# A causal attention and gated feed-forward block on eight cores: high key tiles weighed as tokens instead of values, nine transposes a head, and a reordered opening and end

## Chip, cores and metric

The kernel runs on the 8 cores of one Trainium2 chip. Cores 0 to 3 are one die, 4 to 7 the other. The metric is the device time in microseconds of the slowest core. Three runs of the kernel before took 395.08, 394.82 and 395.04 us, median 395.04.

## What is computed

Two sequences of 1024 tokens with 512 features pass through attention with 16 heads of 128 and then a feed-forward with 1365 hidden units and weights quantized to three values:

```python
x = x + layernorm(attn(layernorm(x)))   # q, k, v per head; softmax(q k^T / sqrt(128)) with a causal mask; sum over heads of z W_O
x = x + layernorm(ffn(layernorm(x)))    # w -> clip(round(w/s), -1, 1) * s, s = mean|w|; silu(x w1^T) * (x w3^T) w2^T
```

Everything is float32.

## The kernel before

Four cores share a sequence. Each core takes every fourth token as its 256 queries (two tiles of 128: tile 0 from the low 512 positions, tile 1 from the high 512) and computes keys and values of all 1024 tokens itself; nothing is exchanged between cores. Every float32 operand of a big product is split into a rounded high part and a rest, both float32r, and three products (`TERMS`) are summed. So each result in PSUM is copied by ScalarE to its high part (`_hi`) and then subtracted by VectorE to its low part (`_lo`). Raw weights are split likewise, the high part by ScalarE (L480, L485) and the low part by GpSimd (L407, L412).

The order of the work is written out by hand. `steps(h)` gives TensorE's order for head h: scores S (L885, three blocks of 128 x 512: tile 0 with the low keys, tile 1 with the low and with the high keys), the next head's keys K in two halves (L838) and queries Q (L850), transposes T of the probabilities (L893, three groups of four), Z, the weighing of the values (L917, L918), V, the values of the next pair of heads, in four parts of two token tiles each (L868), and O, the output product of this head (L932). `evacuations(h)` gives the order of VectorE and ScalarE. PSUM has eight banks: three `score`, two `tp`, and three `accum` that the rest takes in turn (`take_bank`, L828). The score reductions on VectorE (L689, L693, L697) give the row maxima, ScalarE takes the exponentials (L533), and VectorE adds each head's scaled output to `acc` (L753).

The feed-forward weights are cut to three values on VectorE in heads 7 to 13, 33 pieces of 128 x 512, each an `is_less` (L653) and a combining operation (L656); sums of their absolute values (L645) run in heads 1 to 5. `ROOM` says after which steps they stand. In the feed-forward, `FFN_STEPS` and `FFN_EVACUATIONS` order two up products (L1011), silu, gating (L776), transposes (L1025) and the down product (L1036). L989 is a product whose result is not used; eight and three of them stand in head 15. L946 is the same in the opening, nine times.

In the opening the token tiles come by DMA, are normalised (L599 on VectorE, L468 on ScalarE, statistics L592, the inverse root on GpSimd L395), transposed (L824) and split (L473, L604). The first values start as tiles come in. SyncE issues all loads from one queue in program order, each after the wait that frees its buffer.

Of the kernel before, what the change touches and what calls it, by code (L numbers as in the profile page):

```python
# [52 lines left out]

def steps(h):

    pair, part = h // 2 + 1, 2 * (h % 2)
# [8 lines left out]
    mean = [("M", 0, 0)] if h == MEANS else []  # L70
# [4 lines left out]


def evacuations(h, scalar=False):

    if h == HEADS - 1:
        before, keys = h - 1, ("K", h, 1)
        s, t, o = ([(kind, h, n) for n in range(3)] for kind in "STO")
        z, y = ([(kind, h, n) for n in range(QT)] for kind in "ZY")
        if scalar:

            order = [keys, s[0], ("Z", before, 0), t[0], ("Y", before, 0), z[0], y[0], s[1], s[2]]
        else:
            order = [s[0], keys, ("Z", before, 0), t[0], ("Y", before, 0), s[1], z[0], s[2], y[0]]
        return order + [("O", before, 0), o[0], ("O", before, 1), t[1], t[2], z[1], y[1], ("X", h, 0), o[1]]  # L90
    order = steps(h)
    first, keys = ("T", h, 0), ("K", h + 1, 0)
    order.remove(first)
    order.insert(order.index(keys), first)
# [1011 lines left out]
```

## Time and profile before

| | before |
|---|---|
| median of 3 runs, us | 395.04 (394.82 to 395.08) |
| span of the profiled execution, us | 392.2 (slowest of 8 cores, which lie at 389.3 to 392.2) |
| TensorE matmul busy, us | 369.9 (94%) |
| VectorE busy, us | 267.9 (68%) |
| ScalarE busy, us | 163.7 (42%) |
| GpSimd busy, us | 87.8 (22%) |
| chain that ended last, by engine | PE 67%, DVE 18%, ACT 9% |
| values, L868 | 768 matmuls, 105.3 us |
| cuts, L653 and L656 | 33 each, 34.9 and 30.9 us |
| mean granted TensorE clock, die 0 and 1 | 0.984 and 0.976 |

The profile is of one execution, taken on the slowest core (core 1). The span runs from the first to the last instruction, and the time of a run is longer by what lies around it. Durations of matmuls overlap, so the price of one in a row is the distance between starts.

### The profile page before, as it was taken

The numbers are of one execution on the slowest core, as the hardware profiler recorded it, in microseconds if no ns is written. First come the engines' busy times: TensorE is split into PE (matmuls) and PEld (weight loads), VectorE is DVE, ScalarE is ACT, GpSimd is POOL, SyncE is SP. The second block draws the span as 40 slices with busy tenths as digits, with TensorE's granted clock in tenths as the row PEclk, the third lists the DMA queues.
The fourth block names the chain that finished last, engine by engine and source line by source line (L and its number), as shares of the span: only waits on it lengthen the run. The fifth ranks groups of instructions, "written<-read, shape, count | busy, mean of one in ns | idle before, by whom it ended". The sixth has DMA issues, their size and how long they took to land.

```text
span 392.2 us, 5707 instructions; the slowest of 8 cores (389.3 to 392.2 us)
## 1 busy us (share of the span) xinstructions
PE 369.9 (94%) x2273; PEld 331.4 (85%) x2273; DVE 267.9 (68%) x487; ACT 163.7 (42%) x316; POOL 87.8 (22%) x65
## 2 busy tenths in 40 slices
PE   6999999999999999999799979999799999989994
PEld 5889989898989898988788869989688888868883
DVE  4643447776777675549679797887969797685235
ACT  3673536353535353435161632527061534442330
POOL 3643305030503050306012060304103030112001
PEclk9999999999999999999699998999899999999998
DMA  7579894122102220222003020030202010010001
GB/s 206 197 220 299 272 299 131 42 50 86 52 30 59 78 53 29 59 77 65 17 1 134 3 80 2 0 135 0 82 0 81 2 27 2 7 48 0 3 0 54
DMA packets 5915, 29.21 MB, mean 74 GB/s; under 512 B 640, under 2 KB 640, under 8 KB 5504
## 3 DMA queue, kind: packets, MB, share of 16 engines
q1 hardware_dynamic: 5888, 28.84, 24.0%
q8 instruction: 18, 0.29, 0.3%
q14 instruction: 9, 0.07, 0.1%
HBM read 28.31 MB, written 0.52 MB: 74 GB/s over the span
## 4 chain that ended last, share of the span: by engine, by line
PE 67%; DVE 18%; ACT 9%; issue 3%; DMA 2%; SPq 0%; POOLq 0%; POOL 0%; DVEq 0%
PE accum L868 18%; PE accum L838 16%; PE score L885 7%; DVE is_less L653 7%; PE accum L932 5%; PE score L1011 4%; DVE ternary L656 4%; PE accum L850 3%; PE accum L917 3%; ACT w_kqo L480 3%; PE accum L1036 3%; PE tp L893 3%; ACT pt_low L539 2%; PE accum L918 2%; DMA raw_v<-wv 2%
## 5 line engine op out<-in xcount | busy, mean ns | idle before, releaser
L407 POOL TENSOR_TENSOR w_kqo<-raw_kqo,w_kqo 128x1536 fp32r<-128x1536 f32 (+2 forms) x17 | 56.2, 3304 | 240.1 <-ACT w_kqo L480 240.1
L868 PE MATMUL accum<-w_v,tokens 128*128 128x256 f32 x768 | 105.3, 296 | 2.1 <-DVE tokens L604 2.1
L868 PEld LDWEIGHTS accum<-w_v,tokens 128*128 128x128 f32 x768 | 101.5, 203 | 3.6 <-DVE tokens L604 2.5
L838 PE MATMUL accum<-tokens,w_kqo 128*128 128x512 f32 x384 | 92.9, 391 | 0.0
L838 PEld LDWEIGHTS accum<-tokens,w_kqo 128*128 128x128 f32 x384 | 70.9, 188 | 14.1
L533 ACT ACTIVATE probs<-score,small 128x512 f32<-128x512 f32 x48 | 32.7, 685 | 44.7 <-DVE small L689 33.4
L490 ACT ACTIVATE values<-accum 128x512 fp32r<-128x512 f32 x32 | 19.0, 593 | 65.7 <-PE accum L868 65.7
L703 DVE TENSOR_TENSOR pt_low<-tp,pt_low 128x512 fp32r<-128x512 f32 x32 | 22.0, 687 | 35.0 <-ACT pt_low L539 35.0
L932 PE MATMUL accum<-w_kqo,zt 128*128 128x512 f32 x93 | 28.1, 412 | 11.0 <-ACT zt L549 11.0
L614 DVE TENSOR_TENSOR values<-accum,values 128x512 fp32r<-128x512 f32 x32 | 22.0, 686 | 23.3 <-ACT values L490 23.2
L885 PE MATMUL score<-keys,qt 128*128 128x512 f32 x144 | 35.7, 391 | 0.0
L653 DVE TENSOR_SCALAR is_less<-ternary_f,small 128x512 f32<-128x512 f32 x33 | 34.9, 1059 | 0.0
L885 PEld LDWEIGHTS score<-keys,qt 128*128 128x128 f32 x144 | 26.9, 188 | 5.8
L656 DVE SCALAR_TENSOR_TENSOR ternary<-ternary_f,small,is_less 128x512 fp32r<-128x512 f32 x33 | 30.9, 935 | 1.2
L614 DVE TENSOR_TENSOR keys<-accum,keys 128x512 fp32r<-128x512 f32 x32 | 21.8, 680 | 9.7 <-ACT keys L490 9.7
L932 PEld LDWEIGHTS accum<-w_kqo,zt 128*128 128x128 f32 x93 | 15.8, 194 | 14.7 <-ACT zt L549 12.6
L490 ACT ACTIVATE keys<-accum 128x512 fp32r<-128x512 f32 x32 | 19.1, 597 | 21.7 <-PE accum L838 21.7
L850 PE MATMUL accum<-tokens,w_kqo 128*128 128x256 f32 x192 | 26.7, 288 | 0.0
L480 ACT ACTIVATE w_kqo<-raw_kqo 128x1536 fp32r<-128x1536 f32 (+2 forms) x17 | 24.4, 1434 | 0.0
L850 PEld LDWEIGHTS accum<-tokens,w_kqo 128*128 128x128 f32 x192 | 23.9, 188 | 0.1
L753 DVE SCALAR_TENSOR_TENSOR acc<-accum,small,acc 128x512 f32<-128x512 f32 x30 | 22.3, 743 | 0.1
L645 DVE TENSOR_REDUCE small<-ternary_f 128x1 f32<-128x512 f32 x33 | 21.1, 674 | 0.0
(109 smaller groups left out, 495.5 us busy)
## 6 DMA issues: line engine op xcount, KB each, us to landing
raw_kqo<-wkqo SPq DMA_DIRECT2D x15, 768.0 KB, 4.9
ternary_f<-w SPq DMA_DIRECT2D x3, 2816.0 KB, 16.6
raw_v<-wv SPq DMA_DIRECT2D x8, 512.0 KB, 6.4
ternary_f<-x SPq DMA_DIRECT2D x8, 256.0 KB, 7.3
raw_kqo<-wkqo SPq DMA_DIRECT2D x1, 512.0 KB, 9.2
keys_f<-xq SPq DMA_DIRECT2D x1, 512.0 KB, 3.6
out<-values_f SPq DMA_DIRECT2D x2, 256.0 KB, 2.2
mask<-mask_in SPq DMA_DIRECT2D x1, 256.0 KB, 9.0
```

The costliest lines, as they stand in the source:

```text
L407: nc.gpsimd.tensor_tensor(w_kqo[:, n % 2, 1, first:last], raw_kqo[:, first:last], f32(w_kqo[:, n % 2, 0, first:last]), ALU.subtract).then_ ...
L480: nc.scalar.activation(w_kqo[:, n % 2, 0, first:last], raw_kqo[:, first:last], ACT.Copy).then_inc(s_kqo_hi, 1)
L490: nc.scalar.activation(hi, src, ACT.Copy, scale=SCALE if op[0] == "Q" else 1.0).then_inc(s_acc_hi, 1)
L533: nc.scalar.activation(probs[:, half_of(n)], score[n][:, :], ACT.Exp, bias=negmax[:, t:t + 1], scale=-1.0 if half == t else 1.0, accum_out ...
L614: nc.vector.tensor_tensor(lo, src, f32(hi), ALU.subtract).then_inc(s_acc_free, 1)
L653: nc.vector.tensor_scalar(is_less[:, k % 2, :], raw_tern[:, k, :], below[:, w:w + 1], None, ALU.is_lt).then_inc(s_less, 1)
L656: nc.vector.scalar_tensor_tensor(tern[:, k, :], raw_tern[:, k, :], above[:, w:w + 1], is_less[:, k % 2, :], ALU.is_gt, ALU.subtract).then_ ...
L838: ins = nc.tensor.matmul(bank(op)[:, :], w_kqo[:, head % 2, a, c * E:(c + 1) * E], xnt[:, b, c, half_of(half)], start=(c == 0 and n == 0), ...
L850: ins = nc.tensor.matmul(dst, w_kqo[:, head % 2, a, D + c * E:D + (c + 1) * E], own[:, b, c, :, 0:OWN], start=(c == 0 and n == 0), stop=(c ...
L868: ins = nc.tensor.matmul(bank(op)[:, k * 2 * E:(k + 1) * 2 * E], xnt[:, a, c, q_tile(2 * part + k)], w_v[:, pair % 2, b, c * 2 * E:(c + 1) ...
L885: ins = nc.tensor.matmul(score[tile + half][:, :], qt[:, a, q_tile(tile)], kt[:, b, half_of(half)], start=(n == 0), stop=(n == 2))
L932: ins = nc.tensor.matmul(bank(op)[:, :], z_place(op)[:, a, q_tile(t)], w_kqo[:, (h + 1) % 2, b, 2 * D:3 * D], start=(n == 0), stop=(n == 2))
```

## The change

For the low four key tiles of a sequence values are computed as before (two V parts a pair instead of four). For the high four, the tokens themselves are weighed: `weigh_tokens` multiplies the natural-layout tokens `x_rows` with the transposed probabilities of both heads of a pair at once, in four chunks of 128 features (Y), and `project_weighed` (W) multiplies the sums with the value weights, adding to the bank that Z left open.

Each query tile sees only a triangle of one group of key tiles. The low key tiles are stored in reverse order, so the two triangles (tile 0 with low keys, tile 1 with high keys) are disjoint by rows, and VectorE adds them into one (P, "pack", 384 columns). Nine transposes a head are left of twelve. They now wait for the pack.

`probs` is laid out by `PLACES`. Query tile 0 has its own small mask `mask_low`. K/Q weights and O weights are split and loaded apart (`kq`, `o`). GpSimd's order follows `scalar_steps`. VectorE, ScalarE and TensorE each have an order of their own, and banks are assigned by name. Sums of absolute values run in heads 1, 2, 3, 5 and 6; 22 cuts (w1, w3) run in heads 8 to 13, and the 11 of w2 in the feed-forward on a copy of w2 loaded again. The eleven unused products in head 15 are gone. In the opening, products with unused results stand 13 times and 5 times between, and the order of loads, norms and first products is new.

```diff
-WARM_UP = 9
-EARLY = (("V", 0, 0), ("V", 0, 1), ("K", 0, 0), ("V", 0, 2), ("K", 0, 1), ("Q", 0, 0), ("V", 0, 3))
+WARM_UP, BETWEEN = 13, 5
+PLACES = (HK * P, 2 * HK * P, 0)
+EARLY = (("V", 0, 0), ("V", 0, 1), ("K", 0, 0), ("Q", 0, 0), ("K", 0, 1))
+VECTOR_NORMS, SCALAR_NORMS = (0, 1, 2, 3, 6, 7), (4, 5)
+ABS_COUNT = {1: 6, 2: 8, 3: 8, 5: 5, 6: 6}
+MEANS = 7
+CUT_COUNT = {8: 4, 9: 4, 10: 4, 11: 3, 12: 4, 13: 3}
...
 def steps(h):
+    s, t = [("S", h, n) for n in range(QT)], [("T", h, n) for n in range(3)]
+    if h == LAST:
+        return [("O", h - 2, 0), s[0], s[1], ("O", h - 2, 1), ("Z", h - 1, 0), ("Z", h - 1, 1), t[0], t[1], t[2],
+                ("Z", h, 1), ("Z", h, 0), ("O", h - 1, 0), ("Y", h // 2, 0), ("O", h, 0),
+                *[("Y", h // 2, c) for c in range(1, C)], ("W", h - 1, 1), ("W", h, 1), ("O", h - 1, 1), ("X", h, 0),
+                ("O", h, 1)]
+    ahead = [*s, ("K", h + 1, 0), t[0], ("Q", h + 1, 0), t[1], t[2], ("K", h + 1, 1)]
...
+    if h % 2 == 0:
+        return ahead + [("Z", h, 0), ("V", pair + 1, 0)]
...
+    return ahead + [y[0], y[1], *mean, ("Z", h, 0), y[2], y[3], ("half V", pair + 1, 1), ("W", h - 1, 0), ("V", pair + 1, 1),
+                           ("W", h, 0), ("O", h - 1, 0), ("O", h - 1, 1)] + ([("O", h, 0), ("O", h, 1)] if h < LAST - 2 else [])
...
+def vector_steps(h):
+    s, t = [("S", h, n) for n in range(3)] + [("P", h, 0)], [("T", h, n) for n in range(3)]
...
+    order = [s[0], *before, *s[1:], t[0], ("K", h + 1, 0), t[1], ("Q", h + 1, 0), t[2]]
...
+ROOM = ({("S", 2): (4, 2), ("K", 1): (4, 2)},
+        {("S", 2): (4, 2), ("T", 2): (2, 0), ("Y", 3): (2, 1), ("W", 0): (0, 1)})
...
+                    elif op[0] == "P":
+                        dve.wait_ge(s_exp, 3 * h + 3)
+                        nc.vector.tensor_tensor(probs[:, HALF:2 * HALF - P], probs[:, P:HALF], probs[:, HALF:2 * HALF - P],
+                                                ALU.add).then_inc(s_pack, 1)
...
+            def split_sums(hi, lo, main, cross, free):
+                nc.vector.tensor_tensor(place, main, f32(hi), ALU.subtract).then_inc(s_rest, 1)
+                dve.wait_ge(s_rest, rests[0])
+                nc.vector.tensor_tensor(lo, cross, place, ALU.add).then_inc(free, 1)
...
             def transpose_probs(h, part):
-                pe.wait_ge(s_exp, 3 * h + part + 1)
+                if part == 0:
+                    pe.wait_ge(s_exp, 3 * h + 2)
+                    places = [PLACES[1] + j * P for j in range(HK)]
+                else:
+                    pe.wait_ge(s_pack, h + 1)
+                    places = [0] + [HALF + j * P for j in range(3)] if part == 1 else [2 * HALF - P]
...
+            def weigh_tokens(op):
+                if c == 0:
+                    pe.wait_ge(s_t_free, 3 * (2 * pair + 2))
+                    pe.wait_ge(s_rows, HK)
+                elif pair < PAIRS - 1 and c >= 2:
+                    pe.wait_ge(s_y_free, C * pair + c - 1)
...
+                for j in range(HK):
+                    first = OWN * j
+                    q = slice(j * ROWS + first, j * ROWS + P)
+                    nc.tensor.matmul(sums[:, :, first:P], x_rows[:, 0, j, q_tile(c)], p[:, :, q], start=(j == 0), stop=False)
+                    ins = nc.tensor.matmul(sums[:, 0:2, first:P], x_rows[:, 1, j, q_tile(c)], p[:, 0:2, q], start=False,
+                                           stop=(j == HK - 1))
...
+            def project_weighed(op):
+                pe.wait_ge(s_y_free, C * (pair + 1))
+                for c in range(C):
+                    nc.tensor.matmul(z, w_v[:, pair % 2, 0, cols], y_rows[:, c, lane], start=False, stop=False)
+                    ins = nc.tensor.matmul(z[:, 0], w_v[:, pair % 2, 1, cols], y_rows[:, c, lane, 0], start=False,
+                                           stop=(c == C - 1))
...
-            for _ in range(WARM_UP):
-                nc.tensor.matmul(accum[0][:, 0:P], identity[:, :], ones[:, :], start=True, stop=True)
+            keep_busy(WARM_UP)
             x_transpose(0)
             x_transpose(1)
-            for n in range(2, 6):
-                values(("V", 0, n // 2 - 1), [n % 2])
+            keep_busy(BETWEEN)
+            x_transpose(2)
+            x_transpose(3)
+            values(("V", 0, 0))
+            values(("V", 0, 1))
+            for n in range(4, KT):
                 x_transpose(n)
...
-FFN_EVACUATIONS = (("up", 0), ("up", 1), ("x", 1), ("up", 2), ("x1", 0), ("up", 3), ("g", 0), ("g", 1), ("x1", 1),
-                   ("up", 4), ("g", 2), ("up", 5), ("g", 3), ("g", 4), ("g", 5), ("down", 0), ("down", 1))
+FFN_EVACUATIONS = (("up", 0), ("cut", 2), ("up", 1), ("x", 1), ("cut", 1), ("up", 2), ("x1", 0), ("cut", 2), ("up", 3),
+                   ("g", 0), ("g", 1), ("x1", 1), ("cut", 2), ("up", 4), ("g", 2), ("cut", 2), ("up", 5), ("g", 3),
+                   ("cut", 2), ("g", 4), ("g", 5), ("down", 0), ("down", 1))
...
+            sp.wait_ge(s_acc, full(("Q", LAST, 0)))
+            for n, pieces in enumerate((slice(0, UPS * 2), slice(UPS * 2, MC))):
+                sp.dma_start(raw_w2t[:, pieces, :], w2[:, pieces, :]).then_inc(s_w2_again[n], 16)
```

## Rows read from the trace of the kernel before

**Rows 1.** Busy time of the engines, from the page (us, share, instructions)
```profile
PE 369.9 (94%) x2273; PEld 331.4 (85%) x2273; DVE 267.9 (68%) x487; ACT 163.7 (42%) x316; POOL 87.8 (22%) x65
```

**Rows 2.** Windows: us, busy time of each engine, granted clock, DMA share, GB/s
```profile
0.00:33.80 33.80, 29.45 (x183) 26.96 (x184) 16.59 (x33) 17.30 (x26) 17.15 (x30) 1.00 0.74 225
33.80:170.60 136.80, 136.80 (x894) 125.02 (x893) 87.88 (x177) 63.12 (x123) 31.61 (x10) 1.00 0.36 105
170.60:326.20 155.60, 144.58 (x891) 130.24 (x890) 126.47 (x205) 61.56 (x123) 32.11 (x10) 0.96 0.11 40
326.20:353.30 27.10, 25.64 (x146) 20.83 (x144) 20.15 (x46) 12.54 (x31) 2.93 (x5) 1.00 0.08 21
353.30:392.20 38.90, 33.44 (x166) 28.38 (x166) 16.84 (x29) 9.22 (x16) 3.97 (x10) 0.96 0.04 14
92.40:111.90 19.50, 19.50 (x129) 17.82 (x128) 14.40 (x27) 9.49 (x19) 5.87 (x2) 1.00 0.13 41
```

**Rows 3.** Waits of TensorE: us in total, times, longest
```profile
PE accum L932 <- ACT zt L549: 11.0, 7, 2.7
```

**Rows 4.** The two operations of a cut: ns min/median/max, first and last start
```profile
L653 DVE TENSOR_SCALAR is_less<-ternary_f,small x33: 471/481/3218, 180.1 to 325.1; 128x512 f32<-128x512 f32 x33
...
L656 DVE SCALAR_TENSOR_TENSOR ternary<-ternary_f,small,is_less x33: 750/752/2773, 183.3 to 325.6; 128x512 fp32r<-128x512 f32 x33
```

**Rows 5.** Timeline: start us, us, engine, line; GpSimd at 179, both engines at 105
```profile
179.49 3.49 POOL L407 TENSOR_TENSOR w_kqo<-raw_kqo,w_kqo 128x1536 fp32r<-128x1536 f32 x1 [16.05 <-ACT w_kqo L480]
...
104.75 2.41 POOL L412 TENSOR_TENSOR w_v<-raw_v,w_v 128x1024 fp32r<-128x1024 f32 x1
...
106.15 1.29 DVE L726 TENSOR_TENSOR zt<-z_sum,zt 128x256 fp32r<-128x256 f32 x1 [0.48 <-ACT zt L549]
```

**Rows 6.** Window after the wait in head 7
```profile
190.00:192.00 2.00, 2.00 (x10) 1.90 (x10) 1.96 (x5) 0.00 (x0) 0.00 (x0) 0.50 0.00 0
```

**Rows 7.** Timeline of TensorE in head 3, starts of its stages
```profile
92.36 2.21 PE L885 MATMUL score<-keys,qt 128*128 128x512 f32 x9
...
97.14 1.04 PE L893 MATMUL tp<-identity,probs 128*128 128x128 f32 x8
...
98.37 1.67 PE L850 MATMUL accum<-tokens,w_kqo 128*128 128x256 f32 x12
...
99.88 2.89 PE L838 MATMUL accum<-tokens,w_kqo 128*128 128x512 f32 x12
...
102.61 0.39 PE L917 MATMUL accum<-pt_low,values 128*128 128x512 f32 x1
...
102.95 0.37 PE L917 MATMUL accum<-pt_low,values 128*128 128x448 f32 x1
...
103.78 0.32 PE L917 MATMUL accum<-pt_high,values 128*128 128x256 f32 x1
...
104.64 3.12 PE L868 MATMUL accum<-w_v,tokens 128*128 128x256 f32 x24
...
107.59 0.86 PE L932 MATMUL accum<-w_kqo,zt 128*128 128x512 f32 x3
```

**Rows 8.** VectorE groups by shape: busy us, mean ns
```profile
L721 DVE TENSOR_TENSOR z_sum<-accum,z_cross 128x256 f32<-128x256 f32 x15 | 6.3, 422 | 5.9 <-ACT z_cross L545 5.9
...
L664 DVE TENSOR_TENSOR w_v<-raw_v,w_v 128x512 fp32r<-128x512 f32 x1 | 0.7, 693 | 1.2 <-ACT w_v L499 1.2
```

**Rows 9.** Timeline of head 3: last score reduction, last exponential, three sums
```profile
95.20 0.76 DVE L697 CUSTOM_DVE_ANT_0 score<-score,mask,small 128x512 f32<-128x512 f32 x1
...
96.73 0.68 ACT L533 ACTIVATE probs<-score,small 128x512 f32<-128x512 f32 x1
...
107.37 1.86 DVE L645 TENSOR_REDUCE small<-ternary_f 128x1 f32<-128x512 f32 x3
```

**Rows 10.** The opening: warm-up group by shape, and the first values in the timeline
```profile
L946 PE MATMUL accum<-ones,identity 128*128 128x128 f32 x18 | 4.2, 430 | 1.5 <-POOL identity L385 1.5
...
10.63 2.93 PE L868 MATMUL accum<-w_v,tokens 128*128 128x256 f32 x12 [2.13 <-DVE tokens L604]
```

More of the change, by code:

```diff
@@ L39 @@
 PIECES = 3 * MC
+CUTS = 2 * MC
 SCALE = float(E) ** -0.5
@@ L77, in evacuations @@
[L77 to L94, printed above, removed]
-    if h == HEADS - 2:
-        order.remove(("K", h + 1, 1))
-    more = {"Z": lambda op: [("Y", h, op[2])], "S": lambda op: [("S", h, 2)] if op[2] else []}
-    return [x for op in order for x in [op] + more.get(op[0], lambda op: [])(op)]
@@ L125, in ternary_pieces @@
 def ternary_pieces(h):
-    n, heads = h - TERN_FROM, TERN_TO - TERN_FROM
-    return range(n * PIECES // heads, (n + 1) * PIECES // heads) if 0 <= n < heads else ()
+    before = sum(CUT_COUNT[k] for k in CUT_COUNT if k < h)
+    return list(range(before, before + CUT_COUNT.get(h, 0)))
 def block_kernel(nc, x, xq, mask_in, wkqo, wv, w1, w3, w2, out):
@@ L803, in _ @@
                     x1_lo(i)
+                elif kind == "cut":
+                    for m in range(w2_cuts[0], w2_cuts[0] + i):
+                        if m in (0, 2 * UPS):
+                            dve.wait_ge(s_w2_again[m // (2 * UPS)], 16)
+                        ternary(CUTS + m)
+                    w2_cuts[0] += i
                 elif kind == "up":
@@ L889, in transpose_probs @@
             def transpose_probs(h, part):
-                pe.wait_ge(s_exp, 3 * h + part + 1)
-                for j in range(HK):
-                    ins = nc.tensor.transpose(tbank[part][:, j * P:(j + 1) * P],
-                                              probs[:, part * HALF + j * P:part * HALF + (j + 1) * P], identity[:, :])
+                if part < 2 and h and h % 2 == 0:
+                    pe.wait_ge(s_acc_free, done(("O", h - 2, part)))
+                elif h == LAST and part == 1:
+                    pe.wait_ge(s_acc_free, done(("O", h - 2, 1)))
@@ new lines, in weigh_values @@
+                cols, alone = z_cols(op), is_z(op)
+                for j in reversed(range(HK)):
+                    last = min(cols.stop, P + OWN * (j + 1))
+                    q, at = slice(cols.start, last), j * ROWS + P
+                    v, p = v_low[:, pair % 2], pt[:, :, lane, at + cols.start:at + last]
+                    col = j * 2 * E + lane * E
+                    nc.tensor.matmul(z_bank(op)[:, :, q], v[:, 0, col:col + E], p, start=(j == HK - 1), stop=False)
+                    ins = nc.tensor.matmul(z_bank(op)[:, 0, q], v[:, 1, col:col + E], p[:, 0], start=False,
+                                           stop=(alone and j == 0))
@@ L973, in _ @@
                         queries(op)
+                    elif op[0] == "half V":
+                        pe.wait_ge(s_v, op[1])
+                        values(("V", *op[1:]), [0])
+                    elif op[0] == "V" and op[2]:
+                        values(op, [1])
                     elif op[0] == "V":
```

675 lines of the change are left out of this document (424 added, 251 removed).

## Prediction

> **What bounds the kernel now.** I read the page first: TensorE is busy 94% of the span, VectorE 68% [rows 1]. Then the span in windows cut where each head's first score matmul starts, since an average hides stages. Five stages come out [rows 2]: the opening, 33.8 us; heads 0 to 6, 136.8 us, of which heads 1 to 6 take 19.5 us each with TensorE busy in all of it; heads 7 to 13, where the ternary weights are cut, 155.6 us (170.6 to 326.2), so 22.2 each; heads 14 and 15, 27.1 us (to 353.3); the feed-forward, 38.9 us. They add up to 392.2. The median of the runs is 395.04, so 2.8 us lie outside the span, and I leave them.
>
> Two different limits are in there. In heads 0 to 6 only fewer TensorE cycles help. In heads 7 to 13 it has no more to do than in the others, but each takes 2.7 us longer. The list of waits gives TensorE 11.0 us in 7 waits of the output matmuls (L932), one in each such head, the longest 2.7 us [rows 3]. Behind them stands VectorE: a cut is an is_less of 0.48 us and a tensor op of 0.75 us at the median, but the longest took 3.22 and 2.77 us [rows 4]. The long is_less starts at 180.1, and GpSimd's subtraction for the next weights starts at 179.49 and lasts 3.49 us, to 182.98 [rows 5]: the VectorE operation ends 0.3 us after it. A subtraction of two SBUF tiles (L726, 0.42 us by its like) took 1.29 us at 106.15, beside a GpSimd one that ended at 107.16 [rows 5]. The Trainium skill (SBUF — State Buffer, Who interferes with whom) says that the two engines share a pair of ports that one instruction holds to its end, and that a VectorE operation with two SBUF inputs waits for a GpSimd one that reads SBUF. The trace agrees with it in both rows. After the 2.7 us wait the granted clock stood at 0.50, the 1.2 GHz level, and V and O ran at half speed [rows 6]. So a held cut costs 2.7 us of waiting and then 1.5 to 3 us of slow matmuls in heads 7, 9 and 11, which take 24 to 25.2 us; heads 8, 10, 12 and 13 wait 0.7 each and take 20.5.
>
> **The change part by part: TensorE.** All prices are distances between starts in head 3 [rows 7]. Kept: scores, keys, queries, outputs.
> - Values: the two V parts of the high keys go for each pair, 2.95 us each (104.64 to 107.59): -5.90 a pair.
> - Weighing values runs over four key tiles, not eight. The first four tiles' matmuls (768 to 480 columns for main and small term) take 1.17 us (102.61 to 103.78), the other four 0.86 (to 104.64): -1.72 a pair.
> - Transposes: 12 take 1.23 us (97.14 to 98.37), so 9 take 0.92: -0.62 a pair.
> - Weighed tokens (new): per chunk four matmul couples of 768, 576, 384 and 192 columns. From the same rows 0.34 (102.61 to 102.95), 0.28 (a third of what follows to 103.78), and 0.215 for each small one (0.86 / 4): 1.04 a chunk, +4.16 a pair.
> - Projection (new): 8 couples of 384 columns: +1.72 a pair.
>
> Net -2.36, so a pair of heads costs 39.0 - 2.36 = 36.6 us if TensorE never waits. The bounds for the new matmuls: by their columns alone at 2.4 GHz they would be 10,752 columns, 4.5 us instead of 5.9; if the strided operand of four groups costs something, no row shows it, and I allow 0.1 us a couple (24 couples, 2.4 us a pair) above. I take the rows of the nearest shapes.
>
> **VectorE, and the wait that is added.** Per pair it loses 2 V splits (0.6 each), 2 transposed blocks shrink to 128 columns, and it gains 4 token splits and 2 packs. A split is two operations of 256 columns, each 0.42 us [rows 8], so about 0.8: +3.3. A pack adds 384 columns of two SBUF tiles; by the 512-column one of 0.69 us it is 0.52: +1.0. Its busy time of 14.4 us in head 3 [rows 2] includes 7 sums of 0.62 (three in 1.86 [rows 9]); without them 20.4 a pair. 20.4 - 1.2 - 0.8 + 3.3 + 1.0 = 22.7, and with 8 cuts of 1.2 it is 32.3 of 36.6. So on load alone TensorE stays the bound, even in the cutting heads.
>
> On order it is closer. The pack stands on VectorE behind the second score reduction and behind two cuts (or four sums, as long), and the next transposes wait for it. From a head's start at 92.36: the last reduction starts at 2.84 (95.20) and ends at 3.6, two cuts of 1.2 bring it to 6.0, the last exponential ends at 5.05 (start 96.73 plus 0.68) [rows 9], the pack ends at 6.6. TensorE wants those transposes at 4.78 (97.14) + 0.41 (four transposes) + 1.51 (the queries, 98.37 to 99.88) = 6.7 [rows 7]. The margin is 0.1 us. A slip behind it delays T1, then T2 and K1; I allow 0.2 us a head. Weighed tokens: chunk 2 needs chunk 0 split; 1.04 us each with the weighing of values (1.17) between leaves about 1.2 us for a copy of 0.4 and a split of 0.8: even. The projection has a half V part (1.45 us) ahead of it that hides the last split. Output of the odd head follows its projection behind two other outputs (1.4 us), against a copy of 0.4 and a split of 0.8 behind a V split: even as well. I price these two at 0.1 us a pair together, bounded by 0 and 1.
>
> What goes in the cutting heads is the held cut. GpSimd's work is now split: O weights (512 of its 1536 columns, some 1.2 us by a third of 3.49) start after the K copy, 7.0 us into the head; K and Q weights (two thirds, 2.3 us) after the third transposed block, about 9.5; V weights after the pair's last projection. Cuts stand at 3.6 to 6.0, after K1 (11.4, where GpSimd ends at 11.9: up to 0.5 us held, TensorE not waiting for it) and after the last tokens. None begins under a long GpSimd operation. So heads 7 to 13 should run as heads 0 to 6, and no 2.7 us wait should be left. If that cover fails in one place a head, it costs what it costs now, about 3 us a head.
>
> **Opening.** Now V starts at 10.63 [rows 10] and TensorE is nearly full until 33.8. Afterwards two norms and half a V weight split more stand ahead of it on VectorE, and the three cost some 0.5 us each where one is hidden by a load: V starts about 11.8. Then 5.9 of V, 1.6 of transposes, about 0.3 of waiting for K's weights, 2.7 + 1.5 + 2.7 of K, Q, K: 26.5. The loads down to the K and Q weights of head 1 are 3.75 MB, at 225 GB/s [rows 2] 16.7 us; they are wanted at 21.6. The 0.7 us wait for the second K half before the last score of head 0 makes 27.0. The 13 products of nothing, at the pace of the nine now (4.2 us [rows 10], from 1.55 on), end at 7.6, where the first norm ends at 6.9: 0.7 us, but the values' weights end later, so it is hidden; the 5 between fill a wait of 2.1 us that is there now. The bounds are 26 and 32 (the old pace of VectorE in it kept).
>
> **Heads 14 and 15.** TensorE's own work is 9.9 us (head 14) and 16.9 (head 15: the outputs of head 13 and all of the pair's tokens and projection are packed in), 26.8 against 27.1 now. But at the end VectorE is in series: T2 splits end at about 19.6, then output 14, Z split, four token splits with the first norm of x1 between (two tensor operations of 0.75, two statistics passes that I take as long, GpSimd's power between), the last token split at 29.0, projection 29.4, two splits 31.0, transposes of x1 and their split 32.5. TensorE is idle for about 1.9 us before the last chunk. So this stage takes 32.5, +5.4. The second half of it is thin for TensorE, and the fillers that stood there are gone.
>
> **Feed-forward.** 11 cuts (13 us of VectorE) move in. VectorE is busy 16.8 of 38.9 us there [rows 2], so 30 fit. Walking its queue, gated(1) comes at 9.4 us after the stage's start where silu is ready at 8.2, later ones within 1 us of their data; TensorE waits only for the last two cuts, 0.5 us. W2 must be loaded again, 2.8 MB in some 12 us from head 15's start: done before. 39.2 us.
>
> **Sum.** 27.0 + 7 x (36.6 + 0.5) + 32.5 + 39.2 = 358.4, plus 2.8 outside: 361.2. I say 361.
>
> **Rivals.**
> - The pack is late. If the exponentials or an earlier split slip by 1 us in each head, T1 waits as long: 14 heads, +14 us: 375. For: a margin of 0.1 us. Against: the slip does not build up, as each head's end leaves VectorE 2 us free. Chance 0.15.
> - The port stays in the way: one cut or pack a head still falls under a GpSimd operation. At 3 us in each of 6 heads, with the slow clock after it, +18 us: 379. The Trainium skill's rule of the shared port (named above) would have the 16 packs wait too, as they have two SBUF inputs. For: GpSimd's place moves with ScalarE's. Against: the places worked out above. Chance 0.08.
> - The opening stays bound by loads and norms: 32 instead of 27: 366. Chance 0.10.
> - The clock falls in the thin part of head 15. Then the first up product runs at half speed: +3 us, 364. A wait of 2.1 us in the opening did not lower it (clock 1.00 there [rows 2, 10]), three of 2.7 did [rows 3, 6]. Chance 0.35, inside the forecast's own range and counted with it.
> - Slower than before: the pack is the point where it decides. Each head's T1 would wait for exponentials, then cuts held by GpSimd, then the pack, 2.4 us or more in each of 14 heads (34 us / 14): over 395. It needs both first rivals at full price everywhere. Chance 0.03. That nothing much changes, 394 to 396, would need the same by chance: 0.01.
>
> **How the numbers follow.** The forecast's own case, 355 to 366, has 0.60; the opening 0.10, the pack 0.15, the port 0.08, quicker than 355 (new matmuls at their columns alone, -1.4 a pair) 0.03, slower or none 0.04. The range 354 to 377 takes in the first three: 0.85. What a measurement can tell from no change is about 0.2%, 0.8 us. Faster 0.95, same 0.01, slower 0.04.
>
> **What would show it.** The first score starts near 27 us; heads start 18.5 us apart (14.2 and 22.9 within a pair) from first to last, cutting heads included; no L932 wait over 1 us; the pack ends just before the second transposes start; no is_less over 1 us; the feed-forward starts about 319 us into the span and takes 39. It is wrong if a pair takes over 38 us, and then the row to look at is what TensorE's transposes wait for.

## The result, and the profile after

The kernel after takes 365.9 us (median of 4 runs, 364.14 to 367.27) against 394.93 before (394.65 to 395.08): a ratio of 0.9267, 95% interval 0.9239 to 0.9294, so faster by 29 us. The forecast was 361 in a range of 354 to 377; its own case, without any of its rivals, was 355 to 366. A second series gave 0.927 (0.9241 to 0.9299). Four of the experiments ran on a chip where the cores of one die, 4 to 7, were slower in every kernel, and some of the others in heads 4 and 5; these four are read on cores 0 to 3 alone, and best by the time of the cutting heads.

From the page of the kernel after, to be held against [rows 1]; the last line is the chain of work that ended last, by engine:

```profile
span 364.2 us, 5504 instructions; the slowest of 8 cores (360.1 to 364.2 us)
PE 351.4 (96%) x2112; PEld 311.5 (86%) x2112; DVE 264.3 (73%) x563; ACT 158.3 (43%) x332; POOL 93.5 (26%) x83
PEclk9999999999999999999999999999999998789998
PE 87%; DVE 7%; DMA 1%; ACT 1%; POOL 1%; issue 1%; SPq 0%; POOLq 0%; DVEq 0%
```

The chain was 67% TensorE and 18% VectorE and is now 87% and 7%: VectorE has all but left the path. The clock row (one digit for each fortieth of the span, 9.1 us) has a dent in slices 34 to 36, which is head 15 and the first microseconds of the feed-forward, and a small one in the last slice.

Windows of the slowest core, 3, cut as in [rows 2]: opening, heads 0 to 7, heads 8 to 13, heads 14 and 15, feed-forward, and at the end one pair alone (heads 8 and 9):

```profile
0.00:28.10 28.10, 24.39 (x153) 21.98 (x154) 19.38 (x41) 13.08 (x21) 14.03 (x29) 1.00 0.90 283
28.10:177.40 149.30, 149.25 (x931) 133.84 (x930) 103.27 (x229) 71.85 (x153) 43.09 (x25) 1.00 0.31 98
177.40:287.90 110.50, 110.50 (x692) 99.15 (x691) 86.91 (x187) 50.93 (x110) 28.26 (x15) 1.00 0.19 53
287.90:324.70 36.80, 33.65 (x176) 28.18 (x174) 25.56 (x59) 13.38 (x33) 4.14 (x6) 0.86 0.25 86
324.70:364.20 39.50, 33.62 (x166) 28.39 (x166) 29.18 (x50) 9.09 (x16) 3.97 (x10) 0.97 0.05 14
177.40:214.70 37.30, 37.30 (x234) 33.41 (x233) 29.92 (x65) 17.29 (x37) 9.88 (x6) 1.00 0.19 57
```

| stage, us | before | forecast | after |
|---|---|---|---|
| opening | 33.8 | 27.0 | 28.1 |
| heads 0 to 13 | 292.4 | 259.7 | 259.8 |
| heads 14 and 15 | 27.1 | 32.5 | 36.8 |
| feed-forward | 38.9 | 39.2 | 39.5 |
| span | 392.2 | 358.4 | 364.2 |

From the start of head 0 to that of head 14 TensorE is busy in 259.75 of 259.8 us, at the full clock. What is left of waits in the whole span (us in total, times, longest) stands before and after these heads:

```profile
PE accum L1220 <- POOL identity L524: 1.6, 1, 1.6
PE accum L1167 <- DVE y_rows L844: 1.3, 1, 1.3
PE score L1026 <- DVE ternary_f L762: 1.2, 2, 0.9
PE tp L1026 <- DVE ternary_f L762: 0.9, 1, 0.9
PE tp L1113 <- DVE acc L949: 0.9, 1, 0.9
PE accum L1135 <- DVE by_rows L904: 0.4, 1, 0.4
PE accum L1319 <- DVE tokens L833: 0.3, 1, 0.3
PE score L1095 <- DVE qt L784: 0.2, 1, 0.2
```

The 11.0 us in seven waits of the output matmuls [rows 3] are gone. The timeline of head 8, the first with cuts, shows the queue on VectorE as the forecast walked it (start us, us, engine, line):

```profile
177.48 2.20 PE L1095 MATMUL score<-keys,qt 128*128 128x512 f32 x9
...
181.15 0.48 DVE L831 TENSOR_SCALAR is_less<-ternary_f,small 128x512 f32<-128x512 f32 x1
...
183.51 0.55 DVE L898 TENSOR_TENSOR probs<-probs 128x384 f32<-128x384 f32 x1
...
184.21 0.63 PE L1113 MATMUL tp<-identity,probs 128*128 128x128 f32 x4
...
184.59 1.29 POOL L555 TENSOR_TENSOR w_kqo<-raw_kqo,w_kqo 128x512 fp32r<-128x512 f32 x1 [5.89 <-ACT w_kqo L632]
...
186.94 2.40 POOL L545 TENSOR_TENSOR w_kqo<-raw_kqo,w_kqo 128x1024 fp32r<-128x1024 f32 x1 [1.06 <-ACT w_kqo L628]
...
188.96 0.66 DVE L831 TENSOR_SCALAR is_less<-ternary_f,small 128x512 f32<-128x512 f32 x1
```

The pack (L898) ends at 184.06, 6.58 us after the head's start (6.6 was worked out); the second transposes start at 6.73 (6.7). It is done 0.5 us before GpSimd begins on the O weights. One is_less falls under the end of a GpSimd subtraction (to 189.34) and is held for 0.2 us. All 33 cuts together, first the is_less, then the combining operation, each in heads 8 to 13 (x22) and in the feed-forward (x11; ns, min/median/max), where [rows 4] had a longest of 3218 and 2773:

```profile
L831 DVE TENSOR_SCALAR is_less<-ternary_f,small x22: 476/481/664, 181.1 to 283.0; 128x512 f32<-128x512 f32 x22
L831 DVE TENSOR_SCALAR is_less<-tokens_f,small x11: 475/479/482, 331.2 to 350.2; 128x512 f32<-128x512 f32 x11
L833 DVE SCALAR_TENSOR_TENSOR ternary<-ternary_f,small,is_less x22: 750/752/755, 181.7 to 283.5; 128x512 fp32r<-128x512 f32 x22
L833 DVE SCALAR_TENSOR_TENSOR tokens<-tokens_f,small,is_less x11: 750/751/753, 331.7 to 350.7; 128x512 fp32r<-128x512 f32 x11
```

That leaves heads 14 and 15: 36.8 us on core 3, but not on every core. Between the same two instructions (first score matmul of head 14, first up product) the eight cores of this one execution take:

| core | 0 | 1 | 2 | 3 | 4 | 5 | 6 | 7 |
|---|---|---|---|---|---|---|---|---|
| us | 33.7 | 33.9 | 33.9 | 36.8 | 33.1 | 36.7 | 33.9 | 33.2 |
| granted clock | .96 | .96 | .95 | .86 | 1.00 | .86 | .95 | 1.00 |

Two windows of core 3, and the same two of core 4 (columns as in [rows 2]):

```profile
310.00:312.00 2.00, 2.00 (x7) 1.71 (x7) 1.10 (x3) 0.00 (x0) 0.00 (x0) 0.50 0.00 0
322.00:324.00 2.00, 2.00 (x9) 1.54 (x7) 0.85 (x3) 0.66 (x2) 0.00 (x0) 0.50 0.00 0
```

```profile
310.00:312.00 2.00, 2.00 (x14) 1.80 (x13) 1.78 (x5) 0.51 (x2) 0.00 (x0) 1.00 0.00 0
322.00:324.00 2.00, 2.00 (x11) 1.64 (x10) 0.91 (x2) 0.00 (x0) 0.79 (x2) 1.00 0.04 8
```

Both cores are busy for all of 310 to 312, but core 3 gets 7 matmuls done and core 4 14: the first runs at 0.50, the 1.2 GHz level. In this stage the clock fell twice on cores 3 and 5, once on 0, 1, 2 and 6, never on 4 and 7; and the slowest core is the metric. On core 3 the first fall comes behind two waits, 0.89 us for `acc` and 0.40 for `by_rows`, and the second behind the wait of 1.26 for the last token split (clock 1.00 from 320 to 321, 0.56 in the next microsecond).

### The profile page after: what moved, and what is told of

Read it like the earlier page. It is cut to its first block, busy times and chain, and to the rows that moved or that the text cites. A ratio compares the mean times of both kernels' runs of the same rounds, so it can differ in the third digit from the quotient of the medians.

```text
span 364.2 us, 5504 instructions; the slowest of 8 cores (360.1 to 364.2 us)
## 1 busy us (share of the span) xinstructions
PE 351.4 (96%) x2112; PEld 311.5 (86%) x2112; DVE 264.3 (73%) x563; ACT 158.3 (43%) x332; POOL 93.5 (26%) x83
## 4 chain that ended last, share of the span: by engine, by line
PE 87%; DVE 7%; DMA 1%; ACT 1%; POOL 1%; issue 1%; SPq 0%; POOLq 0%; DVEq 0%
PE score L1043 12%; PE accum L1043 12%; PE accum L1073 11%; PE score L1095 8%; PE accum L1055 6%; PE tp L1155 6%; PE score L1293 4%; PE tp L1113 4%; PE accum L1205 3%; PE tp L1156 3%; PE tp L1205 3%; PE accum L1319 2%; PE accum L1135 2%; PE score L1135 2%; PE accum L1180 1%; DMA ternary_f<-x 1%
## 5 line engine op out<-in xcount | busy, mean ns | idle before, releaser
L691 ACT ACTIVATE probs<-score,small 128x512 f32<-128x512 f32 x48 | 32.8, 686 | 49.6 <-DVE small L886 34.5
L1073 PE MATMUL accum<-w_v,tokens 128*128 128x256 f32 x384 | 50.7, 286 | 0.0
L1043 PE MATMUL score<-tokens,w_kqo 128*128 128x512 f32 x192 | 48.0, 398 | 0.0
L1073 PEld LDWEIGHTS accum<-w_v,tokens 128*128 128x128 f32 x384 | 47.3, 191 | 0.2 <-issue 0.2
L1043 PE MATMUL accum<-tokens,w_kqo 128*128 128x512 f32 x192 | 46.3, 390 | 0.0
L1043 PEld LDWEIGHTS accum<-tokens,w_kqo 128*128 128x128 f32 x192 | 36.0, 188 | 7.6 <-DVE w_kqo L772 0.2
L1043 PEld LDWEIGHTS score<-tokens,w_kqo 128*128 128x128 f32 x192 | 34.9, 188 | 6.8
L545 POOL TENSOR_TENSOR w_kqo<-raw_kqo,w_kqo 128x1024 fp32r<-128x1024 f32 x14 | 33.6, 2399 | 13.9 <-ACT w_kqo L628 13.9
L1095 PE MATMUL score<-keys,qt 128*128 128x512 f32 x144 | 35.9, 392 | 0.3 <-DVE qt L784 0.2
L1155 PE MATMUL tp<-by_rows 128*128 128x512 f32 (+1 forms) x116 | 32.6, 346 | 0.0
L1156 PE MATMUL tp<-by_rows 128*128 128x256 f32 (+1 forms) x116 | 27.3, 253 | 0.0
L1055 PEld LDWEIGHTS accum<-tokens,w_kqo 128*128 128x128 f32 x192 | 23.9, 189 | 0.5 <-issue 0.5
L1155 PEld LDWEIGHTS tp<-by_rows 128*128 128x128 f32 x116 | 22.4, 193 | 1.6
L1156 PEld LDWEIGHTS tp<-by_rows 128*128 128x128 f32 x116 | 22.6, 195 | 0.4
```

Of the source, the lines that this page charges most:

```text
L545: nc.gpsimd.tensor_tensor(w_kqo[:, n % 2, 1, 0:2 * D], raw_kq(n), f32(w_kqo[:, n % 2, 0, 0:2 * D]), ALU.subtract).then_inc(s_kq, 1)
L691: nc.scalar.activation(probs[:, PLACES[n]:PLACES[n] + HALF], score[n][:, :], ACT.Exp, bias=negmax[:, t:t + 1], scale=1.0 if n == 1 else -1 ...
L1043: ins = nc.tensor.matmul(bank(op)[:, :], w_kqo[:, head % 2, a, c * E:(c + 1) * E], xnt[:, b, c, half_of(half)], start=(c == 0 and n == 0), ...
L1055: ins = nc.tensor.matmul(dst, w_kqo[:, head % 2, a, D + c * E:D + (c + 1) * E], own[:, b, c, :, 0:OWN], start=(c == 0 and n == 0), stop=(c ...
L1073: ins = nc.tensor.matmul(bank(op)[:, k * 2 * E:(k + 1) * 2 * E], xnt[:, a, c, q_tile(2 * part + k)], w_v[:, pair % 2, b, c * 2 * E:(c + 1) ...
L1095: ins = nc.tensor.matmul(score[tile + half][:, :], qt[:, a, q_tile(tile)], kt[:, b, half_of(half)], start=(n == 0), stop=(n == 2))
```

## Experiments

**The end, part one: is it the clock?** Heads 14 and 15 took 36.8 us on the slowest core where 32.5 were forecast, and the question is what these 4.3 us are. First the kernel after again, beside the experiments:

> The changed kernel once more, as the measure for the three beside it. Both theories: 364 to 367 us, cores between 360 and 364 us of span. If the granted clock is what the sum missed, the cores differ after head 14 and not before it, by whether their clock fell: about 33 us from the first score of head 14 to the first up product where it stayed at 1.00, 34.5 where it fell once, 36.5 or more where it fell twice.

365.96 us (363.94 to 366.97), 0.927 (0.9241 to 0.9299). Heads 14 and 15 take 33.1 to 36.8 us by core; core 3 has two falls (36.8 at .86), core 4 none (33.1). So it repeats. One fall costs less than expected, 33.3 to 33.9 and not 34.5. The cores also differ before head 14, which they reach at 287.3 to 289.2 us.

**Products of nothing in head 15.** Matmuls whose result nobody uses (fillers) stand where TensorE waits:

```diff
+                if h == LAST and part == 1:
+                    pe.wait_ge(s_tern, CUTS)
+                    fill(score[1][:, :], 4)
...
+                    if c == C - 1:
+                        pe.wait_ge(s_acc_free, done(("O", LAST, 0)))
+                        fill(accum[2][:, :], 7)
                     pe.wait_ge(s_y_free, C * (PAIRS - 1) + c + 1)
```

> Unused products in the two places of head 15 where TensorE waits: four before the second transposes, seven before the last chunk of the projection. Theory of the clock: it stays at 1.00 from head 14 to the first down product on most cores, the stage takes 33 us on every core, the slowest span falls to about 361 and the time by 3 to 4 us, to 362 to 363. Theory of the serial chain (VectorE's order makes the stage 36.8 us long, whatever the clock): no change, 365 to 367, or up to 0.5 more where a filler overhangs.

363.51 us, 0.9217 (0.9205 to 0.9229): 2.4 us quicker than the kernel after beside it. All eight cores have clock 1.00 in the stage and take 33.12 to 33.14 us. The fillers do no work that counts and make no result ready sooner, and yet the cores are even: the 3.6 us between 33.1 and 36.8 are the clock. They give less than 3 to 4 because not each run of the kernel after has a core with two falls. Core 3, with two, has a mean clock of 0.983 in both profiled executions. Of the ten runs of the kernel after in both series, seven have a core at 0.983 or lower and take 365.5 to 367.3 us; in the other three no core is below 0.988, and they take 363.9 to 364.1.

**The first wait itself.** VectorE adds the second half of head 13's output to `acc`, for whose bank the transposes wait, ahead of the pack and not behind it:

```diff
-        return [("O", h - 2, 0), *s, ("O", h - 2, 1), ("Z", h - 1, 0), t[0], t[1], t[2], ("O", h - 1, 0),
+        return [("O", h - 2, 0), *s[:3], ("O", h - 2, 1), s[3], ("Z", h - 1, 0), t[0], t[1], t[2], ("O", h - 1, 0),
```

> Only VectorE's order in head 15 changes: the second output of head 13 is added before the pack, in VectorE's 1.5 us wait for the exponentials, so the second transposes no longer wait for it. Serial theory: 0.6 to 0.9 us less, 365. Clock theory: the first of the two idle places shrinks from 1.3 to about 0.5 us, so no core loses its clock at 307 us and the two slowest cores gain 2 to 3 us: 363 to 364; the second drop (about 318 us) stays.

363.63 us, 0.9217 (0.9204 to 0.9229). The wait is 0.3 us where it was 0.9:

```profile
PE tp L1113 <- DVE probs L898: 0.3, 1, 0.3
```

No core has two falls. Four cores have none and take 32.5 us (32.52 to 32.54), the number of the forecast; the others, with one, 32.7 to 33.4. So 0.6 us of the stage were this wait, and with a shorter wait the first of the two falls is gone from all eight cores.

**Both together:**

> Both edits together, the candidate for the best version. Clock theory: 361.5 to 362.5, the clock at 1.00 through head 15 on every core, 0.6 below the fillers alone. Serial theory: 365, as the order alone.

363.30 us (363.18 to 363.55), 0.9212 (0.92 to 0.9224), clock 1.00 and 32.9 to 33.0 us on all cores. It misses the expected 361.5 to 362.5 by 0.8: with the wait gone, the fillers themselves cost 0.4 (33.0 against 32.5), and the cores differ before this stage (first score 27.4 to 28.2; head 5 takes 14.7 to 14.8 us on cores 4 to 7, 14.0 on the others). It is the best kernel of this study, though its interval overlaps those of the two before.

**The cuts, part one: is it their place?** The kernel before with nothing changed but `ROOM`: two cuts follow the last score reduction of each cutting head, none stands at Q and K. The sums of absolute values in heads 1 to 5 move with them; these heads keep their 19.5 us.

```diff
-ROOM = {"Q": (1, 1), "K": (1, 1), "Y": (3, 2), "V": (2, 1)}
+ROOM = {"S": (2, 2), "Y": (3, 2), "V": (2, 1)}
...
-                    if op[0] in ROOM and op[2] % 2 == ROOM_PART[op[0]]:
+                    if op[:3:2] == ("S", 2) or op[0] in ROOM_PART and op[2] % 2 == ROOM_PART[op[0]]:
```

> The kernel before, with cuts and sums in another place only: two after the last score reduction, where VectorE waits 2.4 us for the exponentials and GpSimd is idle, two after the Z split, one after the first V split. Port theory (the cuts moved after the second transposed block only handed the hold to the small sum L711, which took 2.86 us): no VectorE operation is held but the Z split's, no L932 wait over 0.3 us, heads 7 to 13 at 19.5 to 19.8 us, 17 to 19 us less than before: 376 to 378. Theory that VectorE's load or the order is the bound: 383 or more, as in the first attempt.

376.27 us (375.84 to 376.74), 0.9522 (0.9505 to 0.9538). Heads 7 to 13 are 19.5 us each, as heads 1 to 6. All 33 is_less run free:

```profile
L653 DVE TENSOR_SCALAR is_less<-ternary_f,small x33: 474/482/484, 176.3 to 306.8; 128x512 f32<-128x512 f32 x33
```

So a gain of 19.0 us, out of 29 for the whole change, is to be had by where VectorE does its cuts, with none of the new arithmetic.

**Another clear place**, behind the second transposed group:

```diff
-ROOM = {"Q": (1, 1), "K": (1, 1), "Y": (3, 2), "V": (2, 1)}
-ROOM_PART = {"Q": 0, "K": 1, "Y": 0, "V": 0}
+ROOM = {"T": (2, 1), "Y": (3, 2), "V": (3, 2)}
+ROOM_PART = {"T": 1, "Y": 0, "V": 0}
```

> The kernel before with nothing changed but where cuts and sums stand: one cut after the second transposed block, the others after the Z split and the first V split, none just before GpSimd's long subtraction. Port theory: the 11.0 us of L932 waits fall under 3 and the clock stays at 1.00 in heads 7 to 13: 11 to 18 us less, 377 to 384. Theory that VectorE's load in these heads is the bound: no more than 3 us less.

Cores 0 to 3 take 384.7 us (median over all runs), where the kernel before beside it takes 392.2 on the same cores: 7.5 gained, not 11 to 18. The cuts were no longer held (longest is_less 483 ns), but another operation was. Timeline of core 1:

```profile
183.93 3.60 POOL L407 TENSOR_TENSOR w_kqo<-raw_kqo,w_kqo 128x1536 fp32r<-128x1536 f32 x1 [16.06 <-ACT w_kqo L480]
...
184.69 2.86 DVE L711 TENSOR_TENSOR small<-small 128x1 f32<-128x1 f32 x1
```

One number a partition, and it stands until the GpSimd operation ends (187.53 and 187.55). It delays the query split behind it, and the values wait for that bank, 0.8 us at most but in 12 places, heads 1 to 5 (where the sums moved too) and 7 to 13:

```profile
PE accum L868 <- DVE qt L611: 8.8, 12, 0.8
```

So heads 1 to 5 take 20.3 us each instead of 19.5, and heads 7 to 13 only fall from 22.2 to 20.4. What counts is not only that no cut starts under GpSimd, but that nothing else with two SBUF inputs is pushed there.

**The cuts, part two: break the place in the kernel after.** Two cuts behind the third transposed group, under the K and Q weights:

```diff
-ROOM = ({("S", 2): (4, 2), ("K", 1): (4, 2)},
-        {("S", 2): (4, 2), ("T", 2): (2, 0), ("Y", 3): (2, 1), ("W", 0): (0, 1)})
+ROOM = ({("S", 2): (4, 0), ("T", 2): (0, 2), ("K", 1): (4, 2)},
+        {("S", 2): (4, 0), ("T", 2): (2, 2), ("Y", 3): (2, 1), ("W", 0): (0, 1)})
```

> The same two cuts stand behind the third transposed block, so they begin as GpSimd's subtraction of the K and Q weights (2.4 us) begins. Port theory: an is_less of 2 us or more in each of heads 8 to 13, and TensorE waits 2 to 3 us a head: 12 to 20 us more than the changed kernel, slow clock included. Theory that only VectorE's load counts: the same number of operations, at most 5 us more, and no is_less over 1 us.

374.2 us on cores 0 to 3 in the profiled execution (361.4 for those of the kernel after, repeated on another chip). Heads 8 to 13 take 120.9 us on core 1, whose clock stays at 1.00 there, instead of 110.3: +10.6. On cores 0, 2 and 3 the clock also falls once or twice in these heads, and they take 12.0 to 13.5 more. That is the low end of the 12 to 20 expected, and under it on core 1. Timeline and groups of core 1:

```profile
188.47 0.47 DVE L831 TENSOR_SCALAR is_less<-ternary_f,small 128x512 f32<-128x512 f32 x1
188.50 2.68 POOL L545 TENSOR_TENSOR w_kqo<-raw_kqo,w_kqo 128x1024 fp32r<-128x1024 f32 x1 [0.94 <-ACT w_kqo L628]
188.97 2.76 DVE L833 SCALAR_TENSOR_TENSOR ternary<-ternary_f,small,is_less 128x512 fp32r<-128x512 f32 x1
```

```profile
L833 DVE SCALAR_TENSOR_TENSOR ternary<-ternary_f,small,is_less x22: 750/752/2767, 189.0 to 295.7; 128x512 fp32r<-128x512 f32 x22
```

The is_less had begun 0.03 us before GpSimd and kept its length; the combining operation behind it was held 2.0 us. The old stall is back by one line of `ROOM`.

**The pack's margin of 0.1 us.** Three cuts ahead of the pack, not two:

```diff
-ROOM = ({("S", 2): (4, 2), ("K", 1): (4, 2)},
-        {("S", 2): (4, 2), ("T", 2): (2, 0), ("Y", 3): (2, 1), ("W", 0): (0, 1)})
+ROOM = ({("S", 2): (4, 3), ("K", 1): (4, 2)},
+        {("S", 2): (4, 3), ("T", 2): (2, 0), ("Y", 3): (2, 1), ("W", 0): (0, 1)})
```

> Three cuts instead of two stand before the pack in heads 8 to 13 (in heads 10 to 13 one fewer later). If the pack's margin is 0.1 us as the sum has it, each of six heads waits 1.1 us at its second transposes: about 6.5 us more than the changed kernel. If the margin is really some us, nothing changes.

375.6 us on cores 0 to 3. Heads 8 to 13 take 120.5 us on core 1, +10.2 where 6.5 were expected; on cores 0, 2 and 3, where the clock also falls once or twice in these heads, +11.5 to +13.2. The waits and the packs of core 1:

```profile
PE tp L1113 <- DVE probs L898: 9.2, 6, 2.2
```

```profile
L898 DVE TENSOR_TENSOR probs<-probs x16: 546/554/1619, 33.5 to 314.1; 128x384 f32<-128x384 f32 x16
```

The margin is real: one cut more, and the second transposes wait in all six heads. In heads 9, 11 and 13 the wait is 0.9 us, near the 1.1 expected. In heads 8, 10 and 12 it is 2.2, and the second row has the cause: 1.2 us later, the pack itself falls under GpSimd's O weights and takes 1.62 us instead of 0.55.

**Or give the pack more room**, with both cuts behind it:

```diff
+ROOM = ({("S", 2): (4, 0), ("P", 0): (0, 2), ("K", 1): (4, 2)},
+        {("S", 2): (4, 0), ("P", 0): (0, 2), ("T", 2): (2, 0), ("Y", 3): (2, 1), ("W", 0): (0, 1)})
```

> The two cuts of heads 8 to 13 stand behind the pack, so VectorE waits idle for the exponentials (1.4 us) and the splits of the transposed blocks come later. Theory that the pack wait costs something now: faster by up to 1 us. Theory of the sum (the two cuts fill an idle wait and the pack is in time): slower by 0.5 to 1.5 us in each of six heads, 3 to 9 us, with the second cut partly held by the O weights' subtraction on GpSimd.

372.6 us on cores 0 to 3, heads 8 to 13 +10.0 on each of them, over the 3 to 9 expected. Now what follows the pack is late, the split of the transposes and of the queries:

```profile
PE accum L1135 <- DVE qt L784: 4.6, 3, 1.5
PE tp L1155 <- DVE by_rows L904: 4.1, 3, 1.4
```

Three changed places, and each costs 10.0 to 10.6 us in six heads on a core whose clock stays up there, and up to 13.5 where it falls. Of the four places tried in this kernel, the one that it has is the only one where the cuts cost nothing.

**The old fillers.** The eleven unused products of head 15 in the kernel before, taken out:

```diff
-                t[1], t[2], ("W", h, 8), ("Z", h, 1), ("X", h, 0), ("W", h, 3),
+                t[1], t[2], ("Z", h, 1), ("X", h, 0),
```

> The kernel before without the eleven unused products of head 15. Theory of the clock: head 15 has a wait of some 2 us more for TensorE, its clock falls on some cores before the first up product and the slowest core loses 1 to 4 us: 396 to 399. Theory that fillers are idle talk: no change, or up to 0.5 us less.

396.33 us, 1.0026 (1.0017 to 1.0035): 1.0 us slower. Heads 14 and 15 take 27.2 to 27.3 us on all cores of the kernel before, at the full clock. Without the fillers seven of the eight cores lose it and take 27.5 to 28.3; core 3 keeps it and takes 27.3. Two windows of core 6, the thin one and one at the low clock behind it:

```profile
346.00:348.00 2.00, 0.52 (x5) 0.28 (x3) 1.97 (x4) 1.08 (x2) 0.82 (x2) 1.00 0.00 0
...
350.00:352.00 2.00, 1.60 (x8) 1.60 (x8) 1.12 (x4) 0.00 (x0) 0.67 (x2) 0.50 0.03 8
```

**The fillers of the opening**, set back to 9 and 0 in the kernel after (`WARM_UP, BETWEEN = 9, 0`):

> The changed kernel with the opening's unused products as before: 9 ahead, none between the transposes. The sum took them as hidden: no change, 365 to 366.5. If the clock falls without them, V and K run slowly at first and the first score comes 2 to 4 us later than 28: 368 to 370.

367.51 us (365.76 to 367.67), 0.9287 (0.9264 to 0.9309): more than the kernel after, but the intervals overlap for the most part, so the time alone doesn't show it. The stage does. The first score comes at 28.8 to 30.8 us over the cores, not 27.4 to 28.7, or 27.7 to 29.2 in the last experiment, which ran on the same chip and keeps these fillers. Core 3 waits 3.2 us for a norm and is then at the low clock:

```profile
PE tp L1026 <- DVE ternary_f L762: 3.2, 1, 3.2
```

```profile
9.00:12.00 3.00, 1.69 (x8) 1.29 (x7) 2.22 (x6) 1.87 (x4) 1.33 (x3) 0.50 1.02 370
12.00:15.00 3.00, 2.44 (x12) 2.44 (x13) 2.82 (x7) 1.39 (x3) 0.00 (x0) 0.50 1.06 323
```

Eight transposes there take 1.97 us instead of 1.11, and the values start at 14.18, not 12.52. The second group of eight takes 1.97 us on every core, 1.11 or 1.12 on every core of the kernel after. Cores 1, 2 and 6 are given a clock of 1.00 all the same, so I go by the pace. These fillers do more than fill a wait: with them TensorE is at its full pace when the values start.

**Half of w2's cuts.** The is_less of the 11 cuts in the feed-forward are left out, so the down weights are wrong and only the time counts:

```diff
+                if w < 2:
                     nc.vector.tensor_scalar(is_less[:, k % 2, :], raw, below[:, w:w + 1], None, ALU.is_lt).then_inc(s_less, 1)
```

> The cuts of w2 in the feed-forward leave out their is_less and use a stale one, 11 operations of 0.48 us, 5.3 us of VectorE; so the down weights are wrong and the time is read as that of the rest. Theory of the sum (TensorE bounds the feed-forward, the cuts lie beside it): 0 to 0.5 us less. If VectorE bounded it: 4 to 5 us less.

366.25 us (363.46 to 366.81), 0.9254 (0.9219 to 0.9288): no difference from the kernel after that the time could show. The feed-forward takes 39.1 to 39.2 us on seven of eight cores, where six of eight in the kernel after take 39.5 to 39.7. TensorE's 0.3 us wait for the last cut is gone, and of 5.3 us of VectorE work 0.5 came back, the upper end of the expected 0 to 0.5: the cuts are all but hidden there.

## Why the forecast was right, and where it was off

**The cutting heads: right, and shown.** The forecast took the 2.7 us waits and the slow matmuls behind them for one cause, VectorE held by GpSimd. Moving only the cuts took 19.0 us out of the kernel before (heads 7 to 13 from 22.2 to 19.5: 7 x 2.7); moving them back under GpSimd in the kernel after cost 10.6 in six heads on a core that kept its clock. The Trainium skill (SBUF — State Buffer, Who interferes with whom) states that a VectorE operation with two SBUF inputs waits for a GpSimd one that reads SBUF, and the held rows of that kind agree with it: 2.76 us for 0.75, 1.62 for 0.55, 2.86 for 0.15. The is_less reads one SBUF tile and was held as well, for 3.22 us before and 0.66 in the kernel after, where it takes 0.48 alone. The forecast told the rule by two inputs alone, but its own first row, the is_less of 3.22 us, has one.

**The pack: right.** Its end was worked out at 6.6 and measured at 6.58; the rival of the late pack was the right one to fear, as three cuts ahead of it show. Its price of 1 us a head is near the 0.9 of the heads where the pack runs free, and half of the 2.2 where it falls under GpSimd.

**A pair of heads: right in sum (37.1 for 37.2), by two errors.** Its work was put at 36.6, with 0.5 for waits. The starts of stages in head 9, to be held against [rows 7], and the start of the next pair:

```profile
201.54 0.39 PE L1155 MATMUL tp<-by_rows 128*128 128x512 f32 x1
...
203.63 0.48 PE L1135 MATMUL score<-by_rows,values 128*128 128x512 f32 x1
...
204.88 0.43 PE L1155 MATMUL tp<-by_rows 128*128 128x512 f32 x1
...
207.01 1.68 PE L1073 MATMUL accum<-w_v,tokens 128*128 128x256 f32 x12
208.57 0.39 PE L1180 MATMUL accum<-y_rows,w_v 128*128 128x256 f32 x1
...
209.54 1.64 PE L1073 MATMUL accum<-w_v,tokens 128*128 128x256 f32 x12
211.02 0.28 PE L1180 MATMUL score<-y_rows,w_v 128*128 128x256 f32 x1
...
211.90 1.60 PE L1205 MATMUL tp<-w_kqo,zt 128*128 128x512 f32 x6
...
214.72 1.07 PE L1095 MATMUL score<-keys,qt 128*128 128x512 f32 x4
```

The pair takes 37.2 us (214.72 less 177.48) without a wait. Four token chunks take 4.22 (203.63 less 201.54, and 207.01 less 204.88) for 4.16; the projection 0.97 (209.54 less 208.57) and 0.88 (211.90 less 211.02), so 1.85 for 1.72; this weighing of values 1.25 for 1.17. The queries and the second keys together take 0.3 a pair more than in head 3. The values that stayed take 0.2 more than their share before, and the transposes 0.1 less. That is the 0.6. The waits that were allowed for didn't come. VectorE is busy 29.9 us of the pair where 32.3 were forecast; its work before, without the sums, is 20.1 by [rows 2] and the row of the sums, not 20.4. A third error went the other way: heads 12 and 13 take 35.9, because the output of head 13 is done in head 15. The forecast had these 1.4 us in the pair and again in head 15.

**Opening: 28.1 for 27.0.** The values start at 12.52, not at 11.8, behind waits for norms of 0.9 and 0.9 us, and the forecast's terms add up to 27.2, not 27.0 (26.5 and 0.7). That the 13 and 5 fillers are hidden was only half of it: without them TensorE runs at half pace there, and the first score is 1.2 to 2.8 us later by core.

**Heads 14 and 15: the term that was mis-sized.** 32.5 was forecast. Without any fall of the clock it is 33.1 (cores 4 and 7), 0.6 more, which is the `acc` wait that the walk through VectorE's queue had left out; without that wait it is 32.5. The rest, 3.6 us on the slowest core, is the clock. The forecast had named it (+3 us, with a chance of 0.35) and left it out of the sum. It was priced for one core, with one chance; but eight cores each draw, six of eight lost it at least once, and the slowest sets the time. In the profiled executions of both series a core had two falls, and by the mean clocks it was so in seven of the ten runs. That was the likely case, and the sum should have had it: 361 + 3 = 364. The argument against it, that a wait of 2.1 us in the opening left the clock at 1.00, was a misreading. On that core the 12 value matmuls behind the wait took 2.93 us [rows 10], about as long as 24 take in [rows 7], and the next 12 took 1.67, so TensorE was at half pace whatever the clock column says; the first 12 took 2.7 to 2.9 us on all eight cores, and on six of them (0 and 3 to 7) the granted clock stands at 0.50 there.

**Feed-forward: right.** 39.5 for 39.2; it held 11 cuts more, and leaving out 5.3 us of their work gave 0.5.

**The books.** The four stages miss by +1.1, +0.1, +4.3 and +0.3, 5.8 in all; 1.85 us lie outside the span of the profiled run (366.05 less 364.2), where 2.8 had been taken: 361.2 + 5.8 - 0.95 = 366.05.

**Where the 29 us came from:** 19 from the place of the cuts, if it is worth the same in both kernels; 5.7 from the opening; 13 or so from TensorE's work in heads 0 to 13 (14 x 19.5 = 273.0 against 259.8, of which 1.4 moved to head 15); less 9.7 that heads 14 and 15 take more, and 0.6 in the feed-forward. That is about 28 of span; the last one lies outside it. The opening's 5.7 were not taken apart: loads, norms, first products and fillers changed together, and the experiment without the fillers gives back 1.2 to 2.8 of them.

**What stays open:** why one core loses the clock and its neighbour, with the same instructions and nearly the same waits, does not. Busy time in the window before doesn't tell them apart: from 304 to 306 core 0 was busy for 0.84 us and kept the clock, core 3 for 1.01 and lost it.

## What to carry to other kernels

Before buying arithmetic, see in the timeline what GpSimd does under each long VectorE operation: reordering one engine's queue was worth 19 us here, and every operation with two SBUF inputs counts, even one of a single column, and the is_less with one input too. Walk the queue to a tenth of a microsecond before you move a step in it, since a place one cut later cost 10 us. On many cores, price a clock that can fall as if it falls, because the slowest core sets the time; where TensorE runs thin near the end, shorten the wait or fill it; here one gave 2.3 us and the other 2.5.

## What the runs showed of the hardware that was not expected

- Of eight cores with the same program in one execution, two never lost TensorE's clock in heads 14 and 15, four lost it once and two twice: 33.1, 33.7 to 33.9 and 36.8 us. On core 3 the two waits just before the first fall were 0.89 and 0.40 us.
- A VectorE sum of two 128x1 operands in SBUF, usually 0.15 us, took 2.86 beside a GpSimd subtraction of 3.60 (the kernel before with its cuts behind the second transposed group), and 1.21 beside one of 1.27 (head 15 of the kernel after).
- With the cuts moved under GpSimd, an is_less that had begun 0.03 us before GpSimd's operation kept its 0.47 us, and GpSimd took 2.68 instead of 2.40; the operation behind it then waited.
- The granted clock in a window can be given as 1.00 while the pace is that of 0.50 (without the opening's fillers, eight transposes in 1.97 us on cores 1, 2 and 6; in the kernel before, 12 value matmuls in 2.93 us on core 1, where the next 12 took 1.67).
